# Per-column tensor_scalar steps with pointer operands for the inverse square roots and scale factors

### Which function is being tuned?

```python
def _layernorm(x, axis=-1, eps=1e-05):
    m = jnp.mean(x, axis=axis, keepdims=True)
    v = jnp.var(x, axis=axis, keepdims=True)
    return (x - m) / jnp.sqrt(v + eps)

def _rmsnorm(x, g):
    return g * (x * jax.lax.rsqrt(jnp.mean(x * x, axis=-1, keepdims=True) + EPS))

def _act_quant(x):
    scale = 127.0 / jnp.clip(jnp.max(jnp.abs(x), axis=-1, keepdims=True), 0.0001, None)
    return jnp.clip(jnp.round(x * scale), -128, 127) / scale

def _linear_bit(x, w, g):
    return jnp.einsum('bsd,od->bso', _act_quant(_rmsnorm(x, g)), _ternary_quant(w))

x = x + _L0_xattn_ref(_layernorm(x), ctx_2048, ...)
x = x + _L0_ffn_ref(_layernorm(x), ...)     # _linear_bit(silu(_linear_bit(x, w1, g1)) * _linear_bit(x, w2, g2), w3, g3)
x = x + _L1_xattn_ref(_layernorm(x), ctx_2048, itok_BxS_0_1023, ...)
x = x + _L1_ffn_ref(_layernorm(x), ...)     # ends in an rms_norm
```

### What was edited?

Every small step on a 128x2 operand becomes two steps on 128x1, one for each column, and the `scalar_tensor_tensor` steps become `tensor_scalar` steps whose second and third operands are pointers to a column. The links (the semaphore waits) stay one to a step. The diff, cut to its core:

```diff
+def columns(*aps):
+
+    return [[ap[:, t:t + 1] for ap in aps] for t in range(aps[0].shape[-1])]
+
+
 def rsqrt(vec, link, y, v, tmp):
 
-    link(vec.tensor_scalar(y.bitcast(I32), v.bitcast(I32), -0.5, RSQRT_MAGIC, ALU.mult, ALU.add))
-    link(vec.tensor_scalar(v, v, -0.5, None, ALU.mult))
-    cols = [slice(t, t + 1) for t in range(y.shape[-1])]
+    cols = columns(y, v, tmp)
+    link(*[vec.tensor_scalar(y1.bitcast(I32), v1.bitcast(I32), -0.5, RSQRT_MAGIC, ALU.mult, ALU.add) for y1, v1, _ in cols])
+    link(*[vec.tensor_scalar(v1, v1, -0.5, None, ALU.mult) for _, v1, _ in cols])
     for _ in range(3):
-        link(*[vec.scalar_tensor_tensor(tmp[:, c], y[:, c], v[:, c], y[:, c], ALU.mult, ALU.mult) for c in cols])
-        link(*[vec.scalar_tensor_tensor(y[:, c], tmp[:, c], 1.5, y[:, c], ALU.add, ALU.mult) for c in cols])
+        link(*[vec.tensor_scalar(t1, y1, y1, v1, ALU.mult, ALU.mult) for y1, v1, t1 in cols])
+        link(*[vec.tensor_scalar(y1, t1, 1.5, y1, ALU.add, ALU.mult) for y1, _, t1 in cols])
...
     else:
-        link(vec.tensor_scalar(var[:, cols], mv[:, cols, 1], 1e-5, norm["rms_eps"], ALU.add, ALU.mult))
-        link(vec.tensor_tensor(var[:, cols], var[:, cols], mv[:, cols, 1], ALU.add))
+        link(*[vec.tensor_scalar(var[:, t:t + 1], mv[:, t, 1:2], 1e-5, norm["rms_eps"], ALU.add, ALU.mult) for t in tiles])
+        link(*[vec.tensor_scalar(var[:, t:t + 1], var[:, t:t + 1], mv[:, t, 1:2], None, ALU.add) for t in tiles])
     rsqrt(vec, link, k.rstd[:, cols], var[:, cols], norm["tmp"][:, cols])
     if shift:
-        vec.scalar_tensor_tensor(k.shift[:, cols], mv[:, cols, 0], -1.0, k.rstd[:, cols], ALU.mult, ALU.mult).then_inc(norm["ready"], 1)
+        for t in tiles:
+            last = vec.tensor_scalar(k.shift[:, t:t + 1], mv[:, t, 0:1], -1.0, k.rstd[:, t:t + 1], ALU.mult, ALU.mult)
+        last.then_inc(norm["ready"], 1)
...
-                link(vec.tensor_scalar(amax[:, t], amax[:, t], one, 1e-4, ALU.mult, ALU.max))
-                link(vec.reciprocal(inv[:, t], amax[:, t]))
-                link(vec.tensor_scalar(inv[:, t], inv[:, t], one, 127.0, ALU.mult, ALU.mult))
+                link(*[vec.tensor_scalar(a1, a1, one, 1e-4, ALU.mult, ALU.max) for a1, in columns(amax[:, t])])
+                link(*[vec.reciprocal(i1, a1) for i1, a1 in columns(inv[:, t], amax[:, t])])
+                link(*[vec.tensor_scalar(i1, i1, one, 127.0, ALU.mult, ALU.mult) for i1, in columns(inv[:, t])])
...
-            link(vec.tensor_scalar(ms[:], squares[:], 1.0 / FF, 1e-8, ALU.mult, ALU.add))
+            link(*[vec.tensor_scalar(m1, s1, 1.0 / FF, 1e-8, ALU.mult, ALU.add) for m1, s1 in columns(ms[:], squares[:])])
             rsqrt(vec, link, rms[:], ms[:], tmp[:])
-            cols = [slice(t, t + 1) for t in range(NT)]
-            link(*[vec.tensor_scalar(top[:, c], hmax[:, c], rms[:, c], 1e-4, ALU.mult, ALU.max) for c in cols])
-            link(vec.reciprocal(hinv[:], top[:]))
-            vec.scalar_tensor_tensor(hinv[:], hinv[:], 127.0, rms[:], ALU.mult, ALU.mult).then_inc(factors_ready, 1)
-            link(vec.tensor_scalar(hlevel[:], top[:], k.level_127[:, 2:3], None, ALU.mult))
+            link(*[vec.tensor_scalar(t1, h1, r1, 1e-4, ALU.mult, ALU.max) for t1, h1, r1 in columns(top[:], hmax[:], rms[:])])
+            link(*[vec.reciprocal(i1, t1) for i1, t1 in columns(hinv[:], top[:])])
+            link(*[vec.tensor_scalar(i1, i1, 127.0, r1, ALU.mult, ALU.mult) for i1, r1 in columns(hinv[:], rms[:])])
+            vec.sem_inc(factors_ready, 1)
+            link(*[vec.tensor_scalar(l1, t1, k.level_127[:, 2:3], None, ALU.mult) for l1, t1 in columns(hlevel[:], top[:])])
```

More of the change, by code:

```diff
@@ L159, in layernorm_scale @@
     if norm["rms_eps"] is None:
-        link(vec.tensor_scalar(var[:, cols], mv[:, cols, 1], 1e-5, None, ALU.add))
+        link(*[vec.tensor_scalar(var[:, t:t + 1], mv[:, t, 1:2], 1e-5, None, ALU.add) for t in tiles])
     else:
-        link(vec.tensor_scalar(var[:, cols], mv[:, cols, 1], 1e-5, norm["rms_eps"], ALU.add, ALU.mult))
-        link(vec.tensor_tensor(var[:, cols], var[:, cols], mv[:, cols, 1], ALU.add))
+        link(*[vec.tensor_scalar(var[:, t:t + 1], mv[:, t, 1:2], 1e-5, norm["rms_eps"], ALU.add, ALU.mult) for t in tiles])
+        link(*[vec.tensor_scalar(var[:, t:t + 1], var[:, t:t + 1], mv[:, t, 1:2], None, ALU.add) for t in tiles])
     rsqrt(vec, link, k.rstd[:, cols], var[:, cols], norm["tmp"][:, cols])
     if shift:
-        vec.scalar_tensor_tensor(k.shift[:, cols], mv[:, cols, 0], -1.0, k.rstd[:, cols], ALU.mult, ALU.mult).then_inc(norm["ready"], 1)
+        for t in tiles:
+            last = vec.tensor_scalar(k.shift[:, t:t + 1], mv[:, t, 0:1], -1.0, k.rstd[:, t:t + 1], ALU.mult, ALU.mult)
+        last.then_inc(norm["ready"], 1)
 def start(k):
```

### What did one profiled run look like?

One profiled execution on the slowest core, in us unless ns is written; L12 is line 12 of the kernel. 1 busy time (PEld: TensorE's weight loads), 2 busy tenths in 40 slices (PEclk: granted clock), 3 DMA queues, 4 the chain that ended last, 5 costly groups with the idle time before them and its releaser, 6 DMA issues. The chain is left out here.

```text
span 293.8 us, 4922 instructions; the slowest of 8 cores (290.1 to 293.8 us)
## 1 busy us (share of the span) xinstructions
PE 194.6 (66%) x1882; PEld 131.9 (45%) x1903; DVE 248.8 (85%) x465; ACT 167.7 (57%) x196; POOL 161.8 (55%) x105
## 2 busy tenths in 40 slices
PE   0867968736666666667666888008304889889995
PEld 0644555435133434334444665003104668866574
DVE  0469998998899999999999889997898983965885
ACT  1102937786699999999989735006604225355410
POOL 6002772551437886998977779960592078572000
PEclk9999999998799999999999799755755999999999
DMA  4989500000699950000000030000000000000001
GB/s 119 94 202 353 178 2 1 0 2 0 100 137 244 283 178 18 0 2 2 0 2 1 3 109 0 0 0 0 0 0 3 0 0 2 4 0 0 2 0 37
DMA packets 9975, 15.29 MB, mean 52 GB/s; under 512 B 1472, under 2 KB 7424, under 8 KB 9728
## 3 DMA queue, kind: packets, MB, share of 16 engines
q1 hardware_dynamic: 7616, 13.41, 17.6%
q0 software_dynamic: 2336, 1.57, 4.3%
HBM read 16.29 MB, written 0.26 MB: 56 GB/s over the span
## 5 line engine op out<-in xcount | busy, mean ns | idle before, releaser
L990 DVE TENSOR_SCALAR_CACHE_REDUCE neg_scores<-ps_s,neg_q_step 128x1024 f32<-128x1024 f32 x64 | 79.9, 1273 | 2.2 <-PE ps_s L936 2.2
L1058 POOL TENSOR_SCALAR probsT<-words 128x2048 bf16<-128x2048 uint8 x31 | 58.5, 1897 | 21.2 <-ACT words L912 12.6
L1019 ACT ACTIVATE probs<-neg_scores,exp_bias 128x2048 uint8<-128x2048 f32 x32 | 63.8, 1995 | 2.9 <-DVE exp_bias L995 2.9
L936 PE MATMUL ps_s<-kT,qT 128*128 128x512 bf16 x113 | 35.7, 394 | 3.5 <-PEq L292 1.4
L946 PE MATMUL ps_w<-ident,probs 128*128 128x128 bf16 x244 | 18.7, 219 | 25.2 <-DVE words L910 12.6
L946 PEld LDWEIGHTS ps_w<-ident,probs 128*128 128x128 bf16 x244 | 14.3, 97 | 37.9 <-issue 34.8
L327 PE MATMUL ps_k<-w_qkv,condT 128*128 128x256 f32 x64 | 16.8, 422 | 12.5 <-DMA condT<-in_condT 10.6
L495 POOL TENSOR_TENSOR rest<-kf,parts 128x1024 f32<-128x1024 f32 x4 | 8.5, 2130 | 26.0 <-ACT parts L421 26.0
L912 ACT ACTIVATE words<-ps_w 128x1024 uint16<-128x1024 uint16 x20 | 20.3, 1016 | 2.5 <-PE ps_w L946 2.3
L960 PEld LDWEIGHTS ps_o<-v_int,probsT 128*128 128x128 bf16 x512 | 17.1, 97 | 10.3 <-POOL probsT L1058 2.9
L646 POOL TENSOR_TENSOR g_hat<-g_w,g_inv 128x1024 bf16<-128x1024 bf16 x6 | 11.4, 1900 | 16.4 <-POOLq L1134 13.9
(11 more groups left out here) (274 smaller groups left out, 508.1 us busy)
## 6 DMA issues: line engine op xcount, KB each, us to landing
condT<-in_condT SPq DMA_DIRECT2D x4, 512.0 KB, 13.1
w_o<-in_W_oH SPq DMA_DIRECT2D x1, 2048.0 KB, 24.2
w<-in_L_ffn_w1T SPq DMA_DIRECT2D x1, 1024.0 KB, 13.7
w<-in_L_ffn_w2T SPq DMA_DIRECT2D x1, 1024.0 KB, 14.9
w<-in_L_ffn_w3T SPq DMA_DIRECT2D x1, 1024.0 KB, 17.0
g_w<-in_L_ffn_w_gate_up POOLq DMA_DIRECT2D x1, 1024.0 KB, 18.5
uqT<-in_W_uqT SPq DMA_DIRECT2D x1, 768.0 KB, 13.5
wqr<-in_W_qr_twice SPq DMA_DIRECT2D x1, 768.0 KB, 19.8
```

Source lines behind the costliest of these rows:

```text
L936: last = pe.matmul(ps_s[m % SLOTS][:, j * 512:(j + 1) * 512], k.qT[:, t, h % 2, h // 2, :], k.kT[:, h // 2, cols], start=True, stop=True)
L990: vec.tensor_scalar(neg[:, n % NEGS, c * HALF:(c + 1) * HALF], ps_s[m % SLOTS][:], k.neg_q_step[:, t, h:h + 1], None, ALU.mult, ALU.min, a ...
L1019: act.activation(probs[:, n % BUFS, :], neg[:, n % NEGS, :], ACT.Exp, bias=bias[:, n % BUFS:n % BUFS + 1], scale=-1.0, accum_out=k.expsum[ ...
L1058: pool.tensor_scalar(probsT[:, n % BUFS], flat(words[:, n % WORD_BUFS]).bitcast(U8).rearrange("p (b n r) -> p b r n", r=2, n=P), 1.0, 0.0, ...
```

### What were the times without the change?

| | |
|---|---|
| time, median of 3 runs | 297.31 us (296.97 to 298.21) |
| the profiled execution: its own time, and its span | 295.53 us, 293.8 us |
| PE busy | 194.6 us (66%) |
| DVE (VectorE) busy | 248.8 us (85%) |
| ACT (ScalarE) busy | 167.7 us (57%) |
| POOL (GpSimd) busy | 161.8 us (55%) |

### What did the forecast say?

Between 180 and 224 us VectorE's program order was taken to set the pace, mostly tiny steps waiting for GpSimd. Sum: 297.3 - 5 (first chain) - 4 (second) + 0.3 (elsewhere) = 288.6 us, range 284.5 to 293.0.

### Faster or slower?

The kernel now needs 2.4% less time.

| | before | after |
|---|---|---|
| time, median of 4 runs each | 297.16 us | 289.44 us |
| ratio, 95% interval | | 0.9756 (0.9714 to 0.9798) |
| the profiled execution: its own time, and the span of its slowest core | 295.53 us, 293.8 us | 288.48 us, 286.7 us |
| mean span of the eight cores in it | 292.4 us | 283.9 us |

The account below looks back on a forecast made before the run.

Parts of the forecast that it names:

- One column of tensor_scalar does not wait: Small VectorE steps beside GpSimd: a 128x1 tensor_scalar took 0.21 us in the middle of a pass, so it seems not to wait.
- Two open points of the forecast: Whether a 128x1 tensor_scalar also waits when its scalars are immediates or GpSimd runs a two-input pass; the cited rows left this unshown.
- the way to 299 us: Strongest rival: 128x1 tensor_scalar waits in those cases, some pairs split over two passes, about 299 us; chance of slower 0.04.
- eleven pairs in the first chain: First rsqrt chain: eleven pairs at about 0.36 us with gaps, 4 us where 15.9 were spent, 12 us less.
- nine in the second: Second rsqrt chain: nine pairs, 3.3 us where 12.0 were spent, 9 us less.
- The 0.33 us that stood for every pair: Price of a pair of 128x1 tensor_scalar steps in the new form, put at 0.33 us.
- Of the 12 us, 7 were to be lost: Behind the first chain: wide steps of both tiles wait up to 2 us each for GpSimd; 7 us lost, 5 kept.
- wide two-input steps alone: Quantizing and centring of both tiles, behind the first chain, each expected to wait up to 2 us for GpSimd's passes.
- against 5 and 4: Behind the second chain: three wide steps meet GpSimd's remaining passes, one to two us each; about 5 us lost, 4 kept.
- the 0.3 us forecast for such places: Elsewhere, where GpSimd is idle: the split columns add some 0.3 us in all.

### Why was the prediction right, and which of its steps were off?

The kernel was forecast at 288.6 us (284.5 to 293.0) and took 289.44 us. The times of stretches below are those of one core, the same in each kernel, unless said otherwise. Two chains of small VectorE steps are spoken of: the first runs from the start of the first inverse square root of layer 0's FFN to the start of the quantizing of tile 0, the second from the mean square of the gated values to the start of the wide step behind its scale factors.

**The main cause.** In two spells, 177 to 193 us and 209 to 220 us, VectorE's small steps ran beside GpSimd's passes over 128x1024 (most of 1.0 to 2.1 us each), and a step that needs what the pass holds lasts as long as the pass. In the kernel before, a pass and the pair of steps beside it:

```profile
217.95 2.11 POOL L663 TENSOR_TENSOR g_w<-g_w,g_hat 128x1024 bf16<-128x1024 bf16 x1
218.05 2.10 DVE L115 SCALAR_TENSOR_TENSOR f_rms<-f_tmp,f_rms 128x1 f32<-128x1 f32 x2
```

The kernel before with only those passes cut to 128x64 showed the cause directly: the two chains fell from 16.43 and 12.89 us to 3.52 and 3.51 us, and the kernel ran 22 us shorter, with the old steps unchanged. The change leaves the passes and replaces the steps by a form that does not wait: the chains take 4.70 and 4.81 us, and the same with the passes cut. Both parts of the form are needed. With the Newton steps alone rewritten as tensor_scalar the kernel took 291.54 us, and with the columns split but the Newton steps left as scalar_tensor_tensor 295.21 us, beside 296.47 us for the kernel before in the same runs. By the Trainium skill, "SBUF — State Buffer", section "Who interferes with whom", VectorE meets GpSimd on a shared pair of ports when it has two SBUF inputs or runs in a 2-port mode, and an instruction with at most one SBUF input outside those modes does not. The runs agree: 1.82 us for a pair of scalar_tensor_tensor on one column beside a pass, in the kernel with only the columns split, and 0.33 us for a pair of tensor_scalar on one column beside a pass, in the changed kernel. By the Trainium skill, "VectorE: DVE Perf Modes", section "Mode 2×_2P", the 2-port mode wants the outermost dimension that is longer than one to be even (or odd and equal in source and destination). A tensor_scalar on two columns took 1.76 us beside a pass, in the kernel with only the Newton steps rewritten, which fits an even dimension. One column, which has no dimension longer than one, did not wait; no odd count above one was run.

**One column of tensor_scalar does not wait.** This was taken from one row in layer 0's attention, 0.21 us in the middle of a GpSimd pass, and it held in every step. Two open points of the forecast, immediates and GpSimd's two-input passes, turned out harmless: the integer start and the halving, both with immediates, take 0.21 us a pair inside such passes, so the way to 299 us did not open.

**The length of the chains came out, but by luck in the price of a step; the steps behind them were left out.** The forecast counted eleven pairs in the first chain, up to and with the first scale step, 4 us, and nine in the second, up to the first factor step, 3.3 us. Between these same points the chains took 4.03 and 3.33 us, where the kernel before had 15.93 and 11.98 us: 11.9 and 8.65 us saved, 12 and 9 forecast. The 0.33 us that stood for every pair came from a pair with one pointer and is right for few of them. A single step takes 0.27 us with two pointers, 0.21 us with one and 0.15 us with immediates, so the two pairs of a Newton step take 0.46 and 0.34 us and a pair with immediates 0.21 us; dear and cheap pairs happened to average 0.37 us with their gaps. The factor steps behind each of these points were put at nothing and became dearer by the split: 0.67 us instead of 0.50, and 1.48 instead of 0.91. With them the chains are those of 4.70 and 4.81 us, thirteen pairs each, and the savings 11.7 and 8.1 us.

**What was given back behind the first chain was near the forecast, in other places.** Of the 12 us, 7 were to be lost, mostly in tile 1, and 5 kept; 5.5 us were lost (15.15 to 20.67 us from the quantizing of tile 0 to the second chain) and 6.2 kept. From the quantizing to the dequantizing levels, tile 0 lost 3.0 us and tile 1 3.6 us. The forecast named wide two-input steps alone, quantizing and centring. The centring of tile 1 took 0.74 us in both kernels; the cast from int8, which has one input, went from 0.43 to 1.15 and 2.22 us, and the 128x2 tensor_tensor that makes the levels, a small step with two SBUF inputs, from 0.15 to 1.84 us, twice. The gating behind them gave 1.3 us back, as VectorE no longer sat idle there for ScalarE. The other cores divide it otherwise (18.6 to 20.7 us for the same stretch).

**Behind the second chain the forecast held too, once the terms are put where it had them.** From the wide step behind the factors to the end of the stage 4.9 us were lost and 3.2 kept, against 5 and 4. Of the 4.9, waits of VectorE's wide steps make 3.7 us. The third rsqrt makes 0.8 (2.55 to 3.32 us): it has no GpSimd beside it and belongs to the 0.3 us forecast for such places. Without it 4.1 us were lost, and 3.9 of the 8.65 us saved were kept. The last 0.4 us lie between the last wide step and that rsqrt, where VectorE waits 0.74 us for TensorE's products behind the wide steps, which went from 1.92 to 3.62 us. Their clock shows in the granted clock (the number before the last two; 0.50 is 1.2 GHz and 1.00 is 2.4 GHz) in stretches of 2 us, before and then after, each around its products:

```profile
224.00:226.00 2.00, 2.00 (x21) 1.73 (x19) 1.31 (x3) 0.80 (x1) 0.00 (x0) 0.71 0.00 0
226.00:228.00 2.00, 2.00 (x17) 1.40 (x15) 1.97 (x5) 0.00 (x0) 0.00 (x0) 1.00 0.00 0
```

```profile
216.00:218.00 2.00, 2.00 (x12) 1.40 (x10) 1.97 (x4) 0.00 (x0) 0.00 (x0) 0.50 0.00 0
218.00:220.00 2.00, 2.00 (x9) 1.02 (x8) 1.19 (x5) 0.00 (x0) 0.00 (x0) 0.64 0.00 0
```

Before, TensorE had worked without a gap since 221.8 us when those products began at 225.3, and the clock rose to 2.4 GHz between 224 and 226 us. After, its work from 208.3 us on is broken by idle time while it waits for VectorE's steps, and the products from 215.2 us on run at 1.2 GHz up to 218 us at least.

**For the places without GpSimd, 0.3 us was too little: the term measured 1.2.** Besides the 0.8 us of the third rsqrt, layer 1 grew by 0.4 us (from the copy of qc, the last step of the stage, to VectorE's last step 55.34 us before, 55.74 after). At the very end of the kernel before, on its slowest core, VectorE waited 0.52 us for the last product, so its small steps had that much to spare. The chain that ended last on the slowest core after (start us, us, what) goes through the small steps instead:

```profile
283.50 0.28 DVE h_tmp L119
283.81 0.22 DVE h_rms L120
284.03 0.03 issue
284.06 0.48 DVE x L1597
```

**What stays open.** From the start of the stage on, this core gained 9.0 us, against 8.7 in the forecast's sum; it entered the stage 1.1 us later, and its span fell by 8.0. The mean span of the eight cores fell by 8.6 us, and the measured time, that of the slowest core, by 7.7. So part of the closeness of 289.44 to 288.6 us is a matter of when the slowest core came in. In the profiled executions the slowest core entered the stage at 172.42 us after and at 170.50 us before, while the mean over the cores was 169.3 us in both. Whether the change widens that spread, or these executions differ by chance, was not tested.

### What carries over to other kernels?

Where small VectorE steps in a serial chain take as long as the GpSimd instruction beside them, look at their form before their size. With GpSimd busy, a tensor_scalar on one column, with the second tensor given as a pointer, took 0.46 us a pair where a pair of scalar_tensor_tensor on the same columns took up to 2.3; with GpSimd idle the new form was the dearer one. Forecast such a change in two parts, the chain that is freed and the next steps that still wait for the same passes: here 19.8 us were freed and 9.4 kept, and cutting the passes to a sixteenth instead was worth 22 us of the kernel's time.

### What did the runs show of the hardware?

- A blocked step lasted until the end of one GpSimd instruction, and the step issued right behind it mostly ran before the next: blocked pairs of scalar_tensor_tensor took 1.0 to 2.3 us in the kernel before, as long as one pass, and not twice that. Not always: in the kernel with only the columns split, one pair was split over two passes on four of the eight cores and took 2.9 us.
- A pointer has a price in a tensor_scalar on 128x1: 0.15 us with immediates, 0.21 us with one pointer, 0.27 us with two.
- How small the operand is does not decide: a 128x2 tensor_tensor took 1.84 us where a 128x2 reciprocal took 0.17 us inside a pass (in the kernel with the Newton steps alone rewritten).
- GpSimd pays as well: its subtracting pass took 2.11 us in the kernel before (at 215.76 us), and 2.60 us in the changed kernel where it began at 208.63 us, while a 128x1024 tensor_scalar of VectorE ran until 209.26 us.
